# Second layer of a routed GNN: the hidden rows of the first three tiles gathered whole and turned by 16 VectorE operations

## What was changed

For tiles 0, 1 and 2 (the first use of each of the three buffers), GpSimd gathers whole rows with one operation. VectorE turns them with 16 transposes of 32 partitions x 128 columns each: a transpose reads partitions 32q to 32q+32 and a quarter r of the columns, and writes to partitions 32r to 32r+32. The copy and the TensorE transposes of tile 0 are gone, and its high and low parts are made from `hT_f` like those of other tiles. SyncE waits for one landing of each buffer. From tile 3 on nothing is changed.

```diff
--- before.py
+++ after.py
@@ -584,7 +584,7 @@
                                  ).then_inc(w2_in.sem, 16)
 
             for s in hrow_in:
-                sp.wait_ge(*s(16 if s is hrow_in[0] else 16 * RQ))
+                sp.wait_ge(*s(16))
             load_expert(1)
             for p in (2, 3):
                 sp.wait_ge(*he_in(HE_IN * (p - 1)))
@@ -718,8 +718,8 @@
                     gather(crow_lo[:], cl_d, i, 0, rest_in)
 
             def gather_hidden(i):
-                if i == 0:
-                    gather(by_row(hrow[0]), t_d.rearrange("e p t d -> (e p t) d"), i, 1, hrow_in[0])
+                if i < HB:
+                    gather(by_row(hrow[i]), t_d.rearrange("e p t d -> (e p t) d"), i, 1, hrow_in[i])
                     return
                 for q in range(RQ):
                     g.indirect_dma_start(hrow[i % HB][:, q, :], None, t_d.rearrange("e p t (r f) -> (e p t r) f", r=RQ),
@@ -1079,11 +1079,6 @@
             act.wait_ge(*l1_done(NE * T))
 
             def turned_high(i):
-                if i == 0:
-                    act.wait_ge(*agg_turned(2))
-                    a.activation(heT[0], ps[:, 3, :].rearrange("p (c n) -> p c n", n=S), ACT.Relu
-                                 ).then_inc(heT_hi_ready.sem, 1)
-                    return
                 act.wait_ge(*hrow_used(i + 1))
                 act.wait_ge(*tiles_done(i))
                 a.activation(heT[0], hT_f[:].rearrange("p (k n) -> p k n", k=KC), ACT.Relu).then_inc(heT_hi_ready.sem, 1)
@@ -1100,7 +1095,7 @@
                              ).then_inc(agn_ready.sem, 1)
 
             def mean_high(i):
-                act.wait_ge(*agg_turned(i + 2 if i > 0 else 1))
+                act.wait_ge(*agg_turned(i + 1))
                 copy(aggT[0], ps[:, 5, :].rearrange("p (c n) -> p c n", n=S)
                      ).then_inc(aggT_hi_ready.sem, 1)
 
@@ -1683,20 +1678,23 @@
 
             def turned_low(i):
                 dve.wait_ge(*heT_hi_ready(i + 1))
-                whole = hT_f[:] if i > 0 else ps[:, 3, :]
-                v.scalar_tensor_tensor(heT[1], whole.rearrange("p (k n) -> p k n", k=KC), 0.0, f32(heT[0]), ALU.max, ALU.subtract
+                v.scalar_tensor_tensor(heT[1], hT_f[:].rearrange("p (k n) -> p k n", k=KC), 0.0, f32(heT[0]), ALU.max, ALU.subtract
                                        ).then_inc(heT_lo_ready.sem, 1)
 
-            def order_hidden():
-
-                dve.wait_ge(*hrow_in[0](16))
-                v.tensor_copy(quartered(hT_f[:]), in_quarters(by_row(hrow[0]))).then_inc(hrow_used.sem, 1)
-
             def turn_hidden(i):
 
-                dve.wait_ge(*hrow_in[i % HB](16 * RQ * (i // HB + 1) if i % HB else 16 + 16 * RQ * (i // HB)))
-                dve.wait_ge(*heT_lo_ready(i))
-                v.transpose(by_pair(hT_f[:]), hrow[i % HB][:].rearrange("p q (k a) -> p q k a", k=KC)).then_inc(hrow_used.sem, 1)
+                dve.wait_ge(*hrow_in[i % HB](16 + 16 * RQ * (i // HB)))
+                if i > 0:
+                    dve.wait_ge(*heT_lo_ready(i))
+                if i >= HB:
+                    last = v.transpose(by_pair(hT_f[:]), hrow[i % HB][:].rearrange("p q (k a) -> p q k a", k=KC))
+                else:
+                    for q in range(RQ):
+                        for r in range(RQ):
+                            piece = by_row(hrow[i])[32 * q:32 * q + 32, 128 * r:128 * r + 128]
+                            last = v.transpose(by_pair(hT_f[32 * r:32 * r + 32])[:, q],
+                                               piece.rearrange("p (k a) -> p k a", k=KC))
+                last.then_inc(hrow_used.sem, 1)
 
             def mean_low(i):
                 dve.wait_ge(*aggT_hi_ready(i + 1))
@@ -1721,7 +1719,7 @@
                 if i == 0:
                     counts_low(i)
                     mean_low(i)
-                    order_hidden()
+                    turn_hidden(0)
                 turned_low(i)
                 if i > 0:
                     counts_low(i)
@@ -2112,13 +2110,6 @@
 
             def part(k, row, first, n):
                 return slots[0:n, bass.ds(k, 1), first:first + D].rearrange("p o d -> p (o d)")
-
-            def turn_hidden():
-
-                pe.wait_ge(*hrow_used(1))
-                for c in range(KC):
-                    last = nc.tensor.transpose(ps[:, 3, c * S:(c + 1) * S], hT_f[:, c * 128:(c + 1) * 128], ident[:])
-                last.then_inc(agg_turned.sem, 1)
 
             def neighbours(i, k, he_here):
 
@@ -2177,8 +2168,6 @@
                 for j, (here, (hi, lo), w) in enumerate((own, means) if i > 0 else (means, own)):
                     pe.wait_ge(*here(i + 1))
                     for c in range(KC):
-                        if i == 0 and j == 0 and c == KC // 2:
-                            turn_hidden()
                         if i > 0 and j == 0 and c == 1:
                             turn_means(i)
                         at_w = (T + w + c) * 1024
```

## The program it belongs to

```python
edge_index = jnp.stack([src, dst])                       # 1250 nodes, 21250 edges, width 512
h = relu(layernorm(x));  x = x + attention_gnn(h, edge_index, W, b_w, a, b_a)
h = relu(layernorm(x));  x = x + moe_gnn(h, ...)

def moe_gnn(x, gate_W, gate_b, Wl, bl, Wr, edge_index):  # 4 experts, 2 layers, top 2
    gates = softmax(x @ gate_W + gate_b)
    top_v, top_i = top_k(gates, 2)
    def sage_conv(h, W_l, b_l, W_r):
        aggr = segment_sum(h[src], dst) * inv_deg
        return aggr @ W_l + b_l + h @ W_r
    for e in range(4):
        h = x
        for l in range(2):
            h = relu(sage_conv(h, Wl[e, l], bl[e, l], Wr[e, l]))
        expert_outs.append(h)
    return sum over the top 2 of expert_out * top_v
```

## The kernel as it stood

| | |
|---|---|
| median of 3 runs | 756.81 us (756.64 to 757.73) |
| profiled execution | 756.29 us, span 754.5 us |
| TensorE matmul busy | 729.8 us (97%) |
| VectorE busy | 407.0 us (54%) |
| ScalarE busy | 291.6 us (39%) |
| GpSimd busy | 189.0 us (25%) |
| mean granted TensorE clock | 0.995 |

### Its profile

One profiled execution on the slowest core, in us unless ns is written; L12 is line 12 of the kernel. 1 busy time (PEld: TensorE's weight loads), 2 busy tenths in 40 slices (PEclk: granted clock), 3 DMA queues, 4 the chain that ended last, 5 costly groups with the idle time before them and its releaser, 6 DMA issues.

```text
span 754.5 us, 11813 instructions
## 1 busy us (share of the span) xinstructions
PE 729.8 (97%) x3658; PEld 589.4 (78%) x3658; DVE 407.0 (54%) x1005; ACT 291.6 (39%) x582; POOL 189.0 (25%) x210
## 2 busy tenths in 40 slices
PE   5899999999999999999999999899999999999995
PEld 3599977878888887777777777778888888888883
DVE  8899889998842649522624424343343343343340
ACT  6966678776642523312413313122222222222221
POOL 4000000000000103831000100275766556456401
PEclk9999999999999999999999999999999999999998
DMA  9000001111401447799698682369846984249910
GB/s 215 27 4 3 4 3 35 34 34 51 154 1 56 129 122 250 210 351 342 205 386 293 223 323 102 117 164 274 308 91 154 253 304 83 55 95 263 342 37 7
DMA packets 46538, 115.18 MB, mean 153 GB/s; under 512 B 8436, under 2 KB 8648, under 8 KB 46457
## 3 DMA queue, kind: packets, MB, share of 16 engines
q1 hardware_dynamic: 28581, 77.60, 32.0%
q0 software_dynamic: 9232, 19.65, 11.5%
q10 hardware_dynamic: 8644, 16.86, 6.7%
HBM read 64.89 MB, written 50.08 MB: 152 GB/s over the span
## 4 chain that ended last, share of the span: by engine, by line
PE 93%; DVE 3%; ACT 1%; issue 1%; POOL 0%; DVEq 0%; ACTq 0%; POOLq 0%
PE ps L1746 16%; PE ps L1748 16%; PE ps L1747 16%; PE ps L2154 7%; PE ps L2153 6%; PE ps L1948 3%; PE ps L1942 3%; PE ps L2015 3%; PE ps L2016 3%; PE ps L1943 3%; PE ps L1823 3%; PE ps L2078 2%; PE ps L1886 1%; PE ps L2164 1%; PE ps L1888 1%; PE ps L1887 1%
## 5 line engine op out<-in xcount | busy, mean ns | idle before, releaser
L2154 PE MATMUL ps<-slots,CTs 125*128 x230 | 91.2, 397 | 0.0
L725 POOL DMA_INDIRECT hrow<-t_d,piece_i x88 | 84.4, 959 | 26.8 <-issue 26.2
L1562 DVE TENSOR_TENSOR he_t<-ps,b_b 125x512 f32<-125x512 f32 x40 | 27.6, 691 | 105.0 <-PE ps L1748 71.9
L1040 ACT ACTIVATE slots<-he_t 125x512 fp32r<-125x512 f32 x40 | 25.4, 635 | 150.7 <-DVE he_t L1562 150.7
L2153 PE MATMUL ps<-slots,CTs 125*128 x207 | 81.6, 394 | 0.0
L1655 DVE CAST CTs<-ps 125x512 fp32r<-125x512 f16 (+1 forms) x69 | 37.3, 596 | 74.9 <-PE ps L2078 74.9
L1746 PE MATMUL ps<-W,agT_hi 128*125 128x512 f32 x160 | 63.5, 397 | 0.0
L1746 PE MATMUL ps<-W,h2T_hi 128*125 128x512 f32 x160 | 63.4, 396 | 0.0
L1748 PE MATMUL ps<-W,agT_lo 128*125 128x512 f32 x160 | 63.3, 396 | 0.0
L1747 PE MATMUL ps<-W,agT_hi 128*125 128x512 f32 x160 | 63.2, 395 | 0.0
L1747 PE MATMUL ps<-W,h2T_hi 128*125 128x512 f32 x160 | 63.2, 395 | 0.0
(11 more groups left out here) (311 smaller groups left out, 1685.9 us busy)
## 6 DMA issues: line engine op xcount, KB each, us to landing
he_d<-slots SPq DMA_DIRECT2D x30, 448.0 KB
slots<-he_d SPq DMA_DIRECT2D x30, 448.0 KB
w_d<-slots SPq DMA_DIRECT2D x3, 4096.0 KB, 18.4
slots<-w_d SPq DMA_DIRECT2D x24, 512.0 KB, 23.9
t_d<-he_t SPq DMA_DIRECT2D x40, 224.0 KB
raw<-in_L_gnn_Wl ACTq DMA_DIRECT2D x4, 1024.0 KB, 9.0
raw<-in_L_gnn_Wr ACTq DMA_DIRECT2D x4, 1024.0 KB, 5.6
slots<-in_L_gnn_Wl ACTq DMA_DIRECT2D x4, 1024.0 KB, 9.7
```

The source lines that it names most:

```text
L725: g.indirect_dma_start(hrow[i % HB][:, q, :], None, t_d.rearrange("e p t (r f) -> (e p t r) f", r=RQ), bass.IndirectOffsetOnAxis(ap=piece_ ...
L1040: a.activation(HE[:, t, 0:D], he_t[:, (x * T + t) % 4, :], ACT.Relu).then_inc(he_hi_ready.sem, 1)
L1562: v.tensor_tensor(in_quarters(he_t[:, n % 4, :]), in_quarters(ps[0:P, bank_of(x, g, t), :]), quartered(b1_b[:, x % 2, :]), ALU.add).then_i ...
L2154: last = mm(o, CTs[:, t, :], part(k, P, t * 1024 + D, P), start=False, stop=t == T - 1)
```

## Expected

TensorE was taken as the limit in the second layer; 16 VectorE transposes at 0.22 to 0.23 us a step, replacing a copy and TensorE transposes, delay tile 0's own half: +1.3 us, 758.1 us, range 757.0 to 759.7.

## On the chip

New time over old: 1.0041, so close to no change.

The change makes the kernel slower: 759.51 us median against 756.61 us, +2.9 us, ratio 1.0041 with a 95% interval of 1.0029 to 1.0052. The time lies in the range that was given; the forecast of +1.3 us is 1.6 us short. The profiled execution took 760.67 us with a span of 758.9 us, 4.4 us over the 754.5 us of before. It is one of the slower ones of the change.

A forecast was written before the change was run, and what follows sets the result against it.

The forecast's parts named there:

- Where the change acts: Second layer: a change pays where it moves tile 0's own half, hardly anywhere else; tiles 1 and 2 should fit.
- The structure of the sum: Tile 0: transposes start at 488.96 us, end at 492.26; 1.46 us later TensorE's matmuls start, about 493.77 instead of 492.89.
- What TensorE saves by not turning the rows itself: Tile 0: four TensorE transposes removed, 0.60 us, of which 0.44 on the chain.
- The step of the transposes: Tile 0 on VectorE: 0.20 us from start to start of 128-column transposes, taken as 0.22 to 0.23, giving +1.3 us.
- The case without overlap: Tile 0: nothing overlaps between transposes, a step of 0.30 us, so TensorE's own half starts 2.4 us later.
- 759.2 to 760 us: Whole kernel: time if the step is 0.30 us or tile 1 is late too; called more likely than 756.3 us.
- The GpSimd gathers and the earlier load: Six gathers fewer (about 1.25 us each), next expert's load some 8 us earlier; TensorE waited for neither, so no gain.
- The faster side: Transposes pipeline and the earlier load eases so much that TensorE's missing transposes win, 756.3 us; chance of faster 0.04.

## Looking back

### Why the prediction was wrong in size

**Cause.** The kernel became 2.9 us slower because tile 0's own half (the matmuls with its own hidden rows) waits for a turn of these rows that takes 5.04 us on VectorE. TensorE's clock also falls in the idle time so made. With the delay left as it is and the idle time filled by 8 matmuls that nobody reads, the kernel took 758.27 us against 756.41, and ten executions lay within 0.12 us: 1.9 us of the loss is the delay. The other 1.0 us of the median went with the filling, which speaks for the clock, but the five executions around that median (759.36 to 759.58 us) have no trace. With 16 transposes of the same size that keep their quarter (of 32 partitions) for four in a row, and so leave the hidden rows wrong, the kernel took 756.83 us against 756.41.

**Where the change acts: right.** The prediction said that only tile 0 would move the end. With the change in tile 0 alone the kernel took 760.49 us against 756.30; with tiles 1 and 2 alone 755.71. The 5 us on VectorE in those two tiles fit in the slack: tile 1's low part was ready at 500.7 us and asked for at 501.3, 0.6 us of slack where before it was 3.8 (497.4 and 501.2).

**The structure of the sum: right.** The prediction added the turn to the start of the old copy and put ScalarE's and VectorE's halves behind it. The first transpose starts at 488.97 us (488.96 in the sum), and from the last one's end to TensorE's own half 1.53 us pass (1.46 in the sum). What TensorE saves by not turning the rows itself (0.4 us) doesn't show, since it waits for the turn anyway. At a step of 0.20 us the terms as printed give 493.72 and not 493.77, a slip of 0.05 us that the forecast doesn't hang on.

**The step of the transposes: mis-sized, and this is the term that failed.** The step is the time from one transpose's start to the next one's. It was taken as 0.20 us, raised to 0.22 or 0.23, as 0.133 us for 128 columns and 0.07 read from a 250-column operation elsewhere that let its successor start early. Measured is 0.316 us. Over 15 steps that is 1.4 us more, so the 16 ended at 494.0 and not near 492.6, and the own half came 2.65 us late and not 1.3. The estimate was good for what it was read from: 16 transposes that stay in one quarter for four in a row took 3.57 us (0.19 us a step inside a quarter, 0.31 where the quarter changes), and four of 128 partitions took 0.88. But the change's operations write to another quarter each time, and then the next one starts only when the last has ended (0.30 us of work, then 0.01). The same number came out with the order of the loops swapped (5.04), where the quarter written stays and the one read changes, and with no crossing at all but a new quarter each time (5.04). Moving data from one quarter to another is itself free: 3.58 with every operation crossing to the next quarter, 3.57 with none. The operations from which the 0.07 was read all started at partition 0, so they could not show the wait; the pattern of partitions in the diff could have.

The case without overlap was priced at +2.4 us, and the trace shows +2.65; it was put down as the less likely one. That its 759.2 to 760 us hold the measured 759.51, and that the stated range does, is in part luck: neither had a lower clock in it, and with the idle time filled the kernel took 758.27.

The Trainium skill, page "VectorE: DVE Perf Modes", section "Two Vector instructions with no wait between them", states this rule: an instruction whose input or output starts in another quadrant than the one that last read or wrote that memory is held until every earlier Vector instruction has finished. By that rule 15 of the 16 of the change are held (all but the first), and 3 of 16 where the quarter stays for four in a row, and the traces agree: 5.04 and 3.57 us. The Trainium skill's page "Vector Engine (DVE) Microarchitecture Reference", section 3.8, states that for 32 partitions cross-quadrant moves are free; the 3.58 against 3.57 us agree.

**The clock: missing from the sum.** The prediction priced the time TensorE waits and not what the wait does to it. In the profiled execution of the change it stood idle 3.2 us behind the means, after another 1.6 us shortly before. The granted clock then was 0.50 for the own half, with 0.427 us a matmul instead of 0.233, and tile 0 lost another 2.4 us; that is one of four executions at 760.7 to 761.2 us. With the change in tile 0 alone one execution had the clock fall a few us earlier, just after the matmuls with the means began. That is cheap, since TensorE would have waited anyway: it took 758.94 us, with the own half at full clock. The earlier load of the next expert (493.0 us instead of 499.9) is ruled out as the cause of the fall: with the change in tile 0 alone it started at 499.3, and the clock fell at 489.8 in the traced execution, while the other three took 759.83 to 761.55 us at mean clocks of 0.991 to 0.993.

Not all of the spread need belong to tile 0. The kernel before has a slower group too, 5 of 25 executions at 757.6 to 757.8 us with a clock of 0.993 or 0.994 against 756.0 to 756.7 for the rest, and 7 of 19 at 757.4 to 758.2 in a second series. No trace of it was taken. But the traced execution of the form that keeps its quarter (758.13 us, where most took 756.8) lost its 1.3 us to a fall of the clock near 43 us, long before tile 0, and ran tile 0 at full clock. So a group 1.3 us up can come from there, and whether the middle group of the change comes from there or from tile 0 is open. That none of the ten executions with the 8 extra matmuls stands higher speaks for tile 0.

**The GpSimd gathers and the earlier load: said to give nothing, gave 0.5 us.** TensorE indeed gained nothing from them. But from the issue of the last store to the end of the span it took 6.3 us instead of 6.8, in six traces with whole-row gathers in tiles 1 and 2 against two without. Those six have the fewer gathers, the earlier load and the 16 transposes in these tiles together; which of them makes it, and how, is open. It is why the loss at full clock is 2.0 us and not 2.5: with the gap filled, the last store was issued 2.5 us later than before and the span grew by 2.0.

**The faster side** (transposes that pipeline so well that TensorE's missing ones win) would have needed the turn to end by about 490.8 us, an estimate: the means end at 492.37 us, and 1.53 us pass between the turn and the own half. Four transposes of 128 partitions do that: 754.70 us against 756.30, with hidden rows in the wrong quarters. The 16 small operations didn't get there: in the best order of theirs that was tried they take 3.57 us.

### What to carry to other kernels

When a wide VectorE operation is cut into pieces of 32 partitions, look at the quarters of successive pieces: here a piece that read or wrote another quarter than the piece before it started only after that one's end, 0.316 us against 0.19 from start to start. Crossing between quarters was free (16 in 3.58 us against 3.57), changing them from one operation to the next was not (5.04), so keep the same pair of quarters (read and written) for as many operations in a row as the data allows. And where a change makes TensorE wait for microseconds, price two things, the wait and the lower clock behind it (here 2.65 and 2.4 us in the traced execution); filling the wait with matmuls that nobody reads tells them apart. Before a group of slower executions is put down to the changed place, look through a trace of one from its start.

### What the runs showed that was not expected

- A 32x128 transpose lasts 0.30 us if the quarter changes and 0.26 if not; the successor starts after 0.316 or 0.19 us.
- The place where the clock falls differs from trace to trace, though the kernels are alike up to there: 494.5 us in the one of the change, 489.4 in the one with 12 extra matmuls, 489.8 with the change in tile 0 alone. It costs 2.4 us in the first place and next to nothing in the last. In one trace it fell at 43 us instead, at a price of 1.3 us.
- The stretch behind the last store's issue is 6.3 us instead of 6.8 when two tiles in the middle gather whole rows. Why is open.
